# Mixture-of-experts stage of an audio tower: blocks of 256 rows, W1 staged per block as the stationary operand

### Which function is being tuned?

```python
h = _L0_tok_ref(x, ...)                      # frames, DFT power, mel, log, projection: 16 streams x 500 tokens x 192
h = h + _L0_attn_ref(_layernorm(h), ...)     # token mixing, three projections, wkv recurrence, gate, output projection
h = h + _L0_ffn_ref(_layernorm(h), ...)      # mixture of experts

def _L0_ffn_ref(x, W1, b1, W2, b2, Wr1, br1, Wr2, br2):
    E = 8; K = 2; D = 192; F = 4 * D
    score = jnp.einsum('bsd,ed->bse', jax.nn.relu(jnp.einsum('bsd,hd->bsh', x, Wr1) + br1), Wr2) + br2
    _, idx = jax.lax.top_k(score, K)
    mask = (jax.nn.one_hot(idx, E) > 0).any(axis=-2)
    w = jax.nn.softmax(jnp.where(mask, score, -jnp.inf), axis=-1)
    out = jnp.zeros_like(x)
    for e in range(E):
        mid = jax.nn.relu(jnp.einsum('bsd,fd->bsf', x, W1[e]) + b1[e])
        ye = jnp.einsum('bsf,df->bsd', mid, W2[e]) + b2[e]
        out = out + w[..., e:e + 1] * ye
    return out
```

### What does the change do?

The second stage works on 62 blocks of 256 rows and then 8 of 128 (odd remainders and the spill), 132 units of 128 rows as before. W1's parts are no longer resident: in turns -2, -1 and 0 each expert's W1 is loaded, split by ScalarE and VectorE and stored to `w1_parts` in DRAM; in the second stage each block's parts (three of 128x768 and one of 80x768 float32, 1.43 MB) are loaded into one of two buffers. W1 is the stationary side and 256 rows are the moving side, so that the relu results come out with F on the partitions, and `turn_mid` and the first relu evictions are gone. The table of blocks takes 37 vector steps instead of 16. W2 is split in turn 9, where W1's lower part was. The token number is stored as an integer in the row, so GpSimd's cast is gone; a block's two adds are issued one after the other, and the next block's wait for both. An extra turn of frame features is dropped.

```diff
-BLOCKS = (2 * TOKENS + E * 127) // 128
+BLOCK = 256
+SINGLES = 8
+MOST = (2 * TOKENS + E * 127) // 128
+DOUBLES = (MOST - SINGLES) // 2
+BLOCKS = DOUBLES + SINGLES
...
+            SPLITS = {-2: (0, 1), -1: (2, 3, 4), 0: (5, 6, 7)}
...
sync, turns -2 to 0:
+                    def w1_load(e):
+                        wait(sp, w1_out, 16 * 5 * (e - 1))
+                        sp.dma_start(split[e % 2][:, 0, :], w1a[:, e, :]).then_inc(w1_raw[e % 2], 16)
+                        sp.dma_start(split[e % 2][:, 2, :], w1b[:, e, :]).then_inc(w1_raw[e % 2], 16)
+                    def w1_store(e):
+                        part = split[e % 2]
+                        sp.wait_ge(w1_hi, 2 * (e + 1))
+                        sp.dma_start(w1_parts[e, :, 0:F], part[:, 1, :]).then_inc(w1_out, 16)
...
+                        sp.wait_ge(w1_lo, 2 * (e + 1))
+                        sp.dma_start(w1_parts[e, :, F:2 * F], part[:, 0, :]).then_inc(w1_out, 16)
...
scalar, in body(i):
+                        if R and r == 0:
+                            act.wait_ge(w1_out, 16 * 5 * E)
...
+                        for e in SPLITS.get(i, ()):
+                            part = split[e % 2]
+                            act.wait_ge(w1_raw[e % 2], 32 * (e // 2 + 1))
+                            for n in (0, 2):
+                                act.activation(part[:, n + 1, :].bitcast(R32), part[:, n, :], ACT.Copy).then_inc(w1_hi, 1)
vector, in body(i):
+                        for e in SPLITS.get(i, ()):
+                            part = split[e % 2]
+                            for n, rows in ((0, slice(0, 128)), (2, slice(CB, 128))):
+                                dve.wait_ge(w1_hi, 2 * e + n // 2 + 1)
+                                dve.tensor_tensor(part[rows, n, :].bitcast(R32), part[rows, n, :], part[rows, n + 1, :],
+                                                  ALU.subtract).then_inc(w1_lo, 1)
+                        if i == 0:
+                            dve.wait_ge(w1_out, 16 * 5 * E)
...
sync, second stage:
+                    def load(b):
+                        wait(sp, added, 16 * b.ahead(-3).at)
...
+                    def stage(b):
+                        wait(sp, b_y, b.ahead(-1).at)
+                        alone(sp)
+                        e = sp.value_load(expert_of[0:1, bass.ds(b.i, 1)], min_val=0, max_val=E - 1)
+                        dst, src = w1_s[b.j % 2].bitcast(F32), w1_parts.rearrange("e p (k f) -> p e k f", f=F)
+                        sp.dma_start(dst[:, 0:3, :], src[:, bass.ds(e, 1), 0:3, :]...).then_inc(w1_in[b.j % 2], 16)
+                        sp.dma_start(dst[0:W1_ROWS, 3, :], src[0:W1_ROWS, bass.ds(e, 1), 3, :]...).then_inc(w1_in[b.j % 2], 16)
+                    def work(b):
+                        if b.ahead(1).there:
+                            load(b.ahead(1))
+                        stage(b)
tensor, second stage:
-                            for k, (x_part, w_part) in enumerate((
-                                    (xh[:, 0:128], w1a_hi), (xh[:, 0:128], w1a_lo), (xh[:, 128:256], w1b_hl),
-                                    (xl[:, 0:128], w1a_hi), (xl[0:CB + 2, 128:256], w1b_hb[0:CB + 2, :, :]))):
-                                mm = pe.matmul(dst, x_part, w_part[:, bass.ds(e, 1), cols], start=(k == 0), stop=(k == 4))
-                    def turn_mid(j, n):
...
+                    def up(b):
+                        w, n = w1_s[b.j % 2], b.halves * 128
+                        pe.wait_ge(w1_in[b.j % 2], 32 * (b.pair + 1))
+                        pe.wait_ge(e_hi, b.i + 1)
+                        pe.wait_ge(e_lo, b.i + 1)
+                        for c in range(FC):
+                            dst, cols = ps[:, MID[c // 2], c % 2 * BLOCK:c % 2 * BLOCK + n], slice(c * 128, (c + 1) * 128)
+                            pe.matmul(dst, w[:, 0, cols], x_hi[:, 0:n], start=True, stop=False)
+                            pe.matmul(dst, w[:, 1, cols], x_hi[:, 0:n], start=False, stop=False)
+                            pe.matmul(dst, w[:, 2, cols], x_hi[:, BLOCK:BLOCK + n], start=False, stop=False)
+                            pe.matmul(dst, w[:, 0, cols], x_lo[:, 0:n], start=False, stop=False)
+                            mm = pe.matmul(dst, w[0:CB + 2, 3, cols], x_lo[0:CB + 2, BLOCK:BLOCK + n], start=False, stop=True)
+                            if c % 2:
+                                mm.then_inc(b_mid, 1)
+                    def work(b):
+                        e = pe.value_load(expert_of[0:1, bass.ds(b.i, 1)], min_val=0, max_val=E - 1)
+                        up(b)
+                        if b.ahead(1).there:
+                            turn_in(b.ahead(1))
+                        down(b, e)
gpsimd, second stage:
-                        pool.tensor_copy(ids[j % 2][:, :], xb[j][:, TOKEN:TOKEN + 1]).then_inc(id_set, 1)
...
-                        pool.wait_ge(added, 16 * (i + 1))
+                    def work(b):
+                        wait(pool, added, 16 * b.at)
+                        for half in range(b.halves):
+                            pool.wait_ge(e_y, b.at + half + 1)
+                            alone(pool)
+                            pool.indirect_dma_start(
+                                out=out, out_offset=bass.IndirectOffsetOnAxis(xb[b.j][:, half, TOKEN:TOKEN + 1].bitcast(U32), 0),
+                                in_=yb[b.j % 2][:, half, :], ..., compute_op=ALU.add).then_inc(added, 16)
```

More of the change, by code:

```diff
@@ L320, in each_block, with __init__, ahead @@
-            def each_block(eng, work):
[L322 to L329, removed]
+            FIRST_BLOCKS = 6
+            PASSES = (DOUBLES - FIRST_BLOCKS) // UN
+            assert FIRST_BLOCKS + PASSES * UN == DOUBLES
+            class At:
+                def __init__(self, base, turn=None):
+                    self.base, self.turn = base, turn
+                    self.j = base % UN
+                    self.i = base if turn is None else turn * UN + base
+                    self.quarter = base // UN if turn is None else turn + base // UN
+                    self.pair = base // 2 if turn is None else turn * 2 + base // 2
+                    self.halves = 2 if turn is not None or base < DOUBLES else 1
+                    self.at = self.i * 2 if self.halves == 2 else DOUBLES + base
+                    self.there = turn is not None or 0 <= base < BLOCKS
+                def ahead(self, n):
+                    return At(self.base + n, self.turn)
@@ L331, in each_turn, with columns @@
+            def each_block(eng, work):
+                for i in range(FIRST_BLOCKS):
+                    work(At(i))
+                with eng.Fori(0, PASSES - 1) as m:
+                    for j in range(UN):
+                        work(At(FIRST_BLOCKS + j, m))
+                for i in range(DOUBLES - UN, BLOCKS):
+                    work(At(i))
+            def columns(v, b):
+                return v.rearrange("p (c m) -> p c m", m=BLOCK)[:, :, 0:b.halves * 128]
             def each_turn(eng, body):
@@ L356, in _ @@
                         sp.dma_start(dst, src).then_inc(weights_in, 16)
+                    for e in range(2):
+                        w1_load(e)
                     for dst, src in LATER:
                         sp.dma_start(dst, src).then_inc(later_in, 16)
[L359 to L363, removed]
+                    load_frames(1)
@@ L364, in _ @@
+                    for i in range(PAIRS - 2):
+                        if i + 4 < PAIRS:
+                            load_frames(i + 4)
                         store_rows(i)
-                    load_frames(PAIRS)
-                    store_rows(PAIRS - 3)
                     sp.wait_ge(mix_pe.sem, mix_pe.all(PAIRS))
                     sp.wait_ge(tok_pe.sem, tok_pe.all(PAIRS))
-                    sp.wait_ge(frame_act.sem, frame_act.all(PAIRS + 1))
+                    sp.wait_ge(frame_act.sem, frame_act.all(PAIRS))
@@ L376, in _ @@
                     store_rows(PAIRS - 2)
-                    sp.wait_ge(wkv_vec.sem, wkv_vec.all(PAIRS))
-                    for e in range(0, E, 2):
-                        sp.dma_start(w2_lo[:, e:e + 2, :, :].bitcast(F32), w2[:, e:e + 2, :, :]).then_inc(raw_r, 16)
                     store_rows(PAIRS - 1)
-                    sp.dma_start(slots[SPARE:SPARE + 128, :], fill_s[:, :]).then_inc(filled, 16)
+                    sp.wait_ge(fill_set, 3)
+                    for n in range(2):
+                        sp.dma_start(slots[SPARE + n * 128:SPARE + (n + 1) * 128, :], fill_s[:, n, :]).then_inc(filled, 16)
@@ L585, in turn_mid @@
-                    def turn_mid(j, n):
-                        i = n * UN + j
-                        for half in range(2):
-                            pe.wait_ge((e_mid0, e_mid1)[half], i + 1)
-                            wait(pe, e_thi, 2 * i)
-                            wait(pe, e_tlo, 2 * i)
-                            for c in range(FC // 2):
```

(130 more changed lines are left out.)

361 lines of the change are left out of this document (121 added, 240 removed).

### What does the profiler show before the change?

How to read it: one execution, slowest core, us unless ns; L and a number is a source line. 1 busy time by engine, 2 the same in 40 slices (tenths; PEclk the granted TensorE clock), 3 DMA queues, 4 the chain that set the end, 5 groups by cost and what they waited for, 6 DMA issues and landing times.

```text
span 1248.4 us, 23255 instructions
## 1 busy us (share of the span) xinstructions
PE 1033.0 (83%) x5564; PEld 860.3 (69%) x5565; DVE 708.7 (57%) x1732; ACT 640.5 (51%) x1301; POOL 534.2 (43%) x428
## 2 busy tenths in 40 slices
PE   4875998888988774355089999999999999999996
PEld 1433564646464534153089999999999999999995
DVE  1265868778786959475544444444444444444443
ACT  2476768585768573444134444444444444444442
POOL 0004137474838383847723333333333333333333
PEclk8888979787978786666589999999999999999998
DMA  3000103030303025252213222333223332333232
GB/s 99 13 13 1 38 0 83 7 86 4 89 1 89 0 76 200 77 190 63 58 34 44 43 44 42 45 44 45 41 41 45 45 45 41 45 41 45 41 45 29
DMA packets 73123, 63.47 MB, mean 51 GB/s; under 512 B 24748, under 2 KB 68728, under 8 KB 72440
## 3 DMA queue, kind: packets, MB, share of 16 engines
q0 software_dynamic: 31296, 25.68, 14.2%
q1 hardware_dynamic: 41783, 37.27, 10.0%
HBM read 30.15 MB, written 32.57 MB: 50 GB/s over the span
## 4 chain that ended last, share of the span: by engine, by line
PE 53%; POOL 11%; DVE 11%; issue 9%; ACT 8%; DMA 7%; SPq 1%; POOLq 0%; DVEq 0%; ACTq 0%
PE ps L582 16%; PE ps L606 10%; POOL slots L846 9%; PE ps L592 6%; PE ps L609 6%; PE ps L430 5%; DMA out_rows<-yb,ids 5%; DVE wkv_cols L969 2%; ACT mixed_cols L663 1%; PE ps L566 1%; DVE wkv_cols L942 1%; POOL wkv_cols L859 1%; DVE late_cols L979 1%; DVE late_cols L983 1%; PE ps L568 1%
## 5 line engine op out<-in xcount | busy, mean ns | idle before, releaser
L889 POOL DMA_INDIRECT out_rows<-yb,ids x132 | 206.0, 1560 | 386.3 <-DMA out_rows<-yb,ids 274.6
L846 POOL DMA_INDIRECT slots<-rows_s,posu x128 | 199.6, 1559 | 135.4 <-issue 135.1
L823 ACT ACTIVATE midt_hi<-ps 128x384 fp32r<-128x384 f32 x264 | 115.2, 489 | 232.1 <-PE ps L592 230.4
L1227 DVE SCALAR_TENSOR_TENSOR yb<-ps,xb,y_lo 128x192 f32<-128x192 f32 x132 | 55.1, 418 | 307.2 <-ACT y_lo L811 279.6
L606 PE MATMUL ps<-w_s,midt_hi 128*128 x792 | 195.8, 355 | 1.5 <-DVE yb L1227 1.5
L430 PE MATMUL ps<-mixed_cols,late_cols 128*128 128x500 f32 x336 | 153.3, 609 | 13.8 <-DVE mixed_cols L934 12.6
L1242 DVE TENSOR_TENSOR midt_lo<-ps,midt_hi 128x384 fp32r<-128x384 f32 x264 | 133.5, 547 | 0.3 <-ACT midt_hi L823 0.3
L430 PEld LDWEIGHTS ps<-mixed_cols,late_cols 128*128 128x128 f32 x336 | 65.3, 201 | 93.4 <-issue 86.7
L606 PEld LDWEIGHTS ps<-w_s,midt_hi 128*128 128x128 f32 x792 | 125.5, 189 | 4.1 <-issue 2.1
L609 PEld LDWEIGHTS ps<-w_s,midt_lo 128*128 128x128 f32 x792 | 125.5, 189 | 0.0
L609 PE MATMUL ps<-w_s,midt_lo 128*128 x792 | 125.5, 267 | 0.0
(11 more groups left out here) (177 smaller groups left out, 2092.0 us busy)
## 6 DMA issues: line engine op xcount, KB each, us to landing
xb<-slots SPq DMA_DIRECT2D x132, 98.0 KB, 1.9
out_rows<-late_cols SPq DMA_DIRECT2D x8, 750.0 KB
w_s<-in_w SPq DMA_DIRECT2D x4, 1152.0 KB, 8.7
late_cols<-in_x SPq DMA_DIRECT2D x9, 390.6 KB
w1b_hl<-in_w1b SPq DMA_DIRECT2D x4, 768.0 KB, 7.1
w1a_lo<-in_w1a SPq DMA_DIRECT2D x4, 768.0 KB, 12.3
out_rows<-yb,ids POOLq DMA_INDIRECT x132, 3.5
slots<-rows_s,posu POOLq DMA_INDIRECT x128, 4.4
```

The lines of the kernel that those rows point to most:

```text
L823: act.activation(midt_hi[:, half * FC // 2:(half + 1) * FC // 2, :], ps[:, MT[half], 0:F // 2].rearrange("p (c m) -> p c m", m=128), ACT.C ...
L846: pool.indirect_dma_start(out=slots, out_offset=bass.IndirectOffsetOnAxis(posu[:, k, g:g + 1], 0), in_=xrow[:, k, g, :], in_offset=None, b ...
L889: pool.indirect_dma_start(out=out, out_offset=bass.IndirectOffsetOnAxis(ids[j % 2][:, 0:1], 0), in_=yb[j % 2][:, :], in_offset=None, bound ...
L1227: dve.scalar_tensor_tensor(yb[j % 2][:, :], ps[:, Y, C:2 * C], xb[j][:, WEIGHT:WEIGHT + 1], y_lo[:, :], ALU.mult, ALU.add).then_inc(e_y, 1)
```

### How fast was the old version?

| what | value |
|---|---|
| median of 3 runs | 1252.85 us |
| the profiled execution | 1250.24 us, span 1248.4 us |
| busy: PE / PEld / DVE / ACT / POOL | 1033.0 / 860.3 / 708.7 / 640.5 / 534.2 us |
| mean granted clock of TensorE | 0.886 |
| HBM read / written | 30.15 / 32.57 MB |
| chain that ended last, by engine | PE 53%, POOL 11%, DVE 11%, issue 9%, ACT 8%, DMA 7% |

### What happened to the run time?

New time over old: 1.0761, so slower.

The changed kernel takes 1349.43 us, the median of 4 runs (1341.78 to 1353.98), against 1254.65 us for the kernel before beside it (4 runs): a ratio of 1.0761, 95% interval 1.0724 to 1.0798. It is 7.6% slower. The profiled execution has a span of 1347.7 us against 1248.4, 99.3 us more.

What follows compares the result with a forecast made beforehand. The prediction took TensorE to bound the second stage. It summed 1250 - 53 (doubles) + 12 (singles) + 25 (first-stage splits) + 2 (first block's W1 wait) = 1236 us, range 1203 to 1285.

Steps and rivals of the forecast that it cites:

- the step that failed: Second stage: W1's 1.43 MB load takes about 6 us and fits within a double block, beside the adds.
- TensorE's work: Second stage: a double block takes 8.03 us against 8.88, saving 53 us over 62 blocks.
- The first stage: Turns -2 to 0: splitting W1 in line, with waits for buffers and stores, costs about 25 us.
- The wait for all stores after turn 0: End of the first stage's W1 splits: a wait for all stores, within the 25 us, not sized alone.
- The first block's wait for W1: Start of the second stage: the first block waits 2 us for its W1.
- The singles: End of the second stage: eight single blocks take about 6 us each instead of 4.44, 12 us lost.
- The rival: Second stage: W1's bursts stretch the chain of adds to 8.8 us a double, 1285 us; slower by over 1% had 0.32.

### Why was the prediction wrong?

It forecast 1236 us, 1203 to 1285; the kernel takes 1349.43.

**The main cause, and the step that failed.** The prediction let W1's transfer of about 6 us fit within a double block "with little room, beside the adds". The 6 us were right (medians of 6.1 and 6.5 to landing); the step that failed is the time of issue. It put no wait ahead of that, as if the transfer started when `down` frees the buffer. In SyncE's program each transfer stands behind a row load that waits until earlier adds have landed. In one block of the trace the buffer was free at about 905 us and the transfer issued at 909.68. A double took 9.65 us. With the transfer issued ahead of the row load, and ScalarE's copy of the loaded rows put behind its relus so that TensorE doesn't wait on them, a double took 7.93 us and the kernel 1243.94 us, 105 us less, with the same traffic. This order is the main cause of the slowdown. The run changed two things; the copy was not moved alone, but with the old order ScalarE waited only 0.2 us a double for the rows, so its place can hardly have given the 1.72 us. The order helps only with the second edit: alone it made the kernel slower, 1567.83 us.

**TensorE's work.** Forecast 8.03 us a double against 8.88 for two blocks, from 0.125 us a matmul of 256 columns. The timeline has 0.12, and with W1's large reloads left out a double took 7.72 us, against 9.21 for two blocks before (the 8.88 came from one block of 4.44 us; over 124 blocks the mean was 4.60). The mechanism was right and the saving larger than thought, but in the changed kernel TensorE idled 1.36 us a double, mostly for W1, and was busy 0.60 longer, of which 0.4 to 0.5, by estimate, went to stretches at 1.2 GHz behind some of the gaps.

**The first stage.** Forecast 25 us for the splits in line; the waits were named rightly and sized too low. Turn 1 starts 45.1 us late, 42.5 are left at the first row load, and with only one expert split the kernel took 1302.67 us, 46.8 less (one run), and its second stage began 57.9 us earlier. The wait for all stores after turn 0, named in passing, is 10.14 us by itself, and a store and a load, 3.84 and 3.99 us, stand in each of two turns beside the splits. The first block's wait for W1 was 5.6 us, not 2.

**The singles.** Forecast 6 us each, measured 8.83 (before: 4.53), 30.1 us lost over the seven intervals and not 12 over eight blocks. A single brings as many bytes of W1 as a double for half the rows. With the large reloads left out it took 5.90 us, so the forecast had priced little beyond its compute. Of the 30.1 us lost, 9.6 are that longer compute, 10.9 are waits for W1, and the last 9.6, what is left by subtraction, go with TensorE's clock, which the forecast put at nothing: the mean granted clock over the singles was 0.75, against 1.00 in the kernel before and without the reloads. With the adds left out a single still took 8.49 us, at a mean clock of 0.74, and with the changed order 9.13, at 0.68 and with only 4.9 us of waits for W1 in all seven.

**The rival.** It said that W1's bursts and the adds share the DMA engines and that the chain of adds grows to 8.8 us, 1285 us in all. The sign was right and the landings did stretch, from 3.5 to 6.8 us. But the chain, each block's adds waiting for those before, does not set the pace: with every second block adding into an array of its own, so that the chain was cut in two, a double still took 9.37 us, and with the order changed, the adds still landing in 5.3 us amid the bursts, 7.93. The stretched landing has a part of another kind: the row load ahead of W1 waits for it, so with the old order its 3.3 us delay W1's issue too. With no adds to wait for, and the old order, a double took 7.88 us; what it would take with adds that land in 3.5 us beside the bursts, no run shows. The Trainium skill, "DMA: Bandwidth & Descriptors", section "Queues, rings and completion order", says that a DMA engine takes its queues in turn, a packet at a time; landings that stretch when a second queue is busy agree with that. Why an add waits for the one before at all, the same page of the Trainium skill gives in "Rules for kernel authors": a write of the same bytes that lands while an accumulate is under way is lost; no run here tries it.

**In one sum.** From the spans: 48.1 us ahead of the first `up`, 27.5 in the doubles, 30.1 in the singles, less 6.4 at the end, are the 99.3 us. The forecast had +27, -53 and +12, so it missed by 21 us ahead of the first `up`, by 80 in the doubles and by 18 in the singles. The changed order turns the 27.5 into -79.0 (all doubles in 491.7 us for 570.7), which then pays for the first stage and the singles.

### What carries over to other kernels?

When a transfer must land within a block, ask first when it is issued: read the issuing engine's program in order, and look for every wait ahead of it, those of other transfers too. A load that reuses a buffer inherits the wait of the slowest reader of that buffer, and hands it to all that stands behind it. And when the order is changed, follow what now stands behind: the same swap cost 218 us (1567.83 against 1349.43 us) as long as ScalarE waited for the delayed rows in the middle of its block, and gained 105 us once the copy stood behind the relus.

The largest wait on the chain that ended last need not be the cause. Two waits that are released by one event look the same in a profile; only taking one of them away tells which one binds. Here GpSimd's 291.9 us of waits for adds, the largest group, were worth 0.28 us a double when the chain was cut.

### What did the runs show of the hardware?

- An indirect add of 128 rows landed 3.5 us after issue with no large transfer in flight, and in 5.3 to 6.8 us amid 1.43 MB bursts. The bursts themselves lost little by the adds: 5.7 us to landing without them, 5.8 with them in the changed order, 6.1 in the changed kernel.
- A row load of 196 KB landed in 2.5 us when no burst was ahead of it, and in 5.1 to 6.0 us when issued behind one in the same queue.
- The clock fell after some short gaps: at 1.00 up to 1.1 us past a gap of 2.6 us, then 0.50 for 3.3 us; over 800 to 1000 us, with 1.36 us idle a double, it was 0.95. Without such gaps (order changed) the granted clock was 1.00 over 800 to 1000 us. In the singles, where TensorE waited 10.9 us in 61.8, the mean was 0.75.
- Float32r matmuls with a new stationary side each time followed each other every 0.12 us at 256 moving columns, against 0.17 at 384.
